# Moving the second batch's statistics and the next pair's context transpositions to earlier slots

**Profiler page.** How to read it: one execution, slowest core, us unless ns; L and a number is a source line. 1 busy time by engine, 2 the same in 40 slices (tenths; PEclk the granted TensorE clock), 3 DMA queues, 4 the chain that set the end, 5 groups by cost and what they waited for, 6 DMA issues and landing times.

```text
span 1583.7 us, 23572 instructions
## 1 busy us (share of the span) xinstructions
PE 1541.9 (97%) x8246; PEld 1266.4 (80%) x8246; DVE 1365.8 (86%) x2617; ACT 1144.7 (72%) x1483; POOL 743.9 (47%) x708
## 2 busy tenths in 40 slices
PE   7999999999999999999999999999999999999996
PEld 6878788787878878888787887878788788887875
DVE  6888998979889798897989989798897988979785
ACT  5676787777777777777767777777777777777663
POOL 4554533555444555434556335654345554444212
PEclk9999999999999999999999999999999999999998
DMA  3111110011110011110111100111100111100000
GB/s 129 59 38 35 38 35 17 24 36 39 35 40 20 18 38 35 40 35 2 39 37 38 35 23 18 37 39 35 40 14 24 38 35 40 35 3 16 17 1 4
DMA packets 21111, 50.79 MB, mean 32 GB/s; under 512 B 4185, under 2 KB 12674, under 8 KB 20610
## 3 DMA queue, kind: packets, MB, share of 16 engines
q1 hardware_dynamic: 20994, 49.29, 9.2%
HBM read 47.98 MB, written 1.17 MB: 31 GB/s over the span
## 4 chain that ended last, share of the span: by engine, by line
PE 66%; DVE 26%; issue 3%; ACT 3%; DMA 0%; POOL 0%; ACTq 0%; POOLq 0%; DVEq 0%
PE out_ps L1369 25%; PE score_ps L1369 24%; DVE p_lo L971 10%; DVE expo L1238 4%; PE bank_a L1592 3%; DVE xh_lo L996 2%; PE bank_b L1445 2%; PE bank_b L1559 2%; PE bank_a L1642 2%; DVE xt_lo L990 1%; PE bank_a L1568 1%; DVE att L1199 1%; DVE att L1191 1%; DVE att_max L1197 1%; DVE mean_var L263 1%
## 5 line engine op out<-in xcount | busy, mean ns | idle before, releaser
L895 ACT ACTIVATE expo<-score_ps 128x1024 f32<-128x1024 f32 (+1 forms) x416 | 427.7, 1028 | 242.0 <-PE score_ps L1369 238.2
L971 DVE TENSOR_TENSOR p_lo<-expo,p_hi 128x1024 fp32r<-128x1024 f32 (+1 forms) x416 | 540.9, 1300 | 12.7 <-ACT p_hi L783 12.3
L783 ACT CAST p_hi<-expo 128x1024 fp32r<-128x1024 f32 (+1 forms) x416 | 434.5, 1045 | 64.9 <-DVE expo L1238 47.4
L1238 DVE TENSOR_SCALAR expo<-expo 128x1024 f32<-128x1024 f32 (+1 forms) x416 | 334.3, 804 | 89.2 <-ACT expo L895 89.1
L290 POOL TENSOR_SCALAR ctx<-ctx,neg_mean,rstd 128x127 f32<-128x127 f32 (+1 forms) x416 | 357.3, 873 | 3.7
L1369 PE MATMUL score_ps<-q_hi,xt_hi 128*128 128x512 f32 x830 | 285.8, 425 | 0.0
L1369 PE MATMUL out_ps<-p_hi,xh_hi 128*128 128x512 f32 (+1 forms) x832 | 268.0, 403 | 17.0 <-DVE p_lo L971 14.1
L1369 PE MATMUL score_ps<-q_lo,xt_hi 128*128 128x512 f32 x830 | 259.1, 393 | 0.0
L1369 PE MATMUL out_ps<-p_lo,xh_hi 128*128 128x512 f32 (+1 forms) x832 | 258.2, 391 | 0.0
L1369 PE MATMUL out_ps<-p_hi,xh_lo 128*128 128x512 f32 (+1 forms) x832 | 257.6, 391 | 0.0
L1369 PE MATMUL score_ps<-q_hi,xt_lo 128*128 128x512 f32 x830 | 257.6, 391 | 0.0
(11 more groups left out here) (314 smaller groups left out, 1919.4 us busy)
## 6 DMA issues: line engine op xcount, KB each, us to landing
ctx<-in_ctx SPq DMA_DIRECT2D x32, 768.0 KB
shared<-recip_row SPq DMA_DIRECT2D x30, 512.0 KB, 3.6
kept_sb<-in_kept SPq DMA_DIRECT2D x1, 1412.0 KB, 5.6
shared<-in_project SPq DMA_DIRECT2D x1, 1090.0 KB, 4.9
ctx<-in_ctx SPq DMA_DIRECT2D x32, 32.5 KB
xq<-in_x SPq DMA_DIRECT2D x16, 64.0 KB, 4.0
kept_sb<-in_values SPq DMA_DIRECT2D x1, 1024.0 KB, 8.8
res<-in_x SPq DMA_DIRECT2D x16, 64.0 KB, 3.7
```

Of the source, the lines that this page charges most:

```text
L783: nc.scalar.copy(p_hi[i % P_BUFFERS][0:m, :], e_buffer(parity, i)[0:m, :]).then_inc(p_hi_ready, 1)
L895: nc.scalar.activation(e_buffer(it.parity, i)[0:m, :], score_ps[i % 2][0:m, :], ACT.Exp).then_inc(exp_ready, 1)
L971: nc.vector.tensor_tensor(p_lo[k][0:m, :], e_buffer(parity, i)[0:m, :], p_hi[k][0:m, :].bitcast(f32), ALU.subtract).then_inc(p_lo_ready, 1)
L1238: nc.vector.tensor_scalar(e, e, float(np.exp(-CLIP)), float(np.exp(CLIP)), ALU.max, ALU.min).then_inc(clipped, 1)
```

**Old kernel.**

| | before |
|---|---|
| median of 3 runs | 1587.26 us |
| the profiled execution | 1585.48 us, span 1583.7 us |
| TensorE busy | 1541.9 us (97%) |
| VectorE busy | 1365.8 us (86%) |
| ScalarE busy | 1144.7 us (72%) |
| GpSimd busy | 743.9 us (47%) |
| granted TensorE clock | 0.996 |
| chain that ended last, largest engines | PE 66%, DVE 26%, ACT 3% |

**Computes.**

```python
def reference(x, ctx, ...):
    # cross attention: latents and context are normalised, 16 heads of 64
    lat = layernorm(layernorm0(x)); c = layernorm(ctx)
    q = lat @ Wq;  k, v = split(c @ Wkv)
    attn = softmax(clip(einsum('bhnd,bhsd->bhns', q, k) * D**-0.5, -11, 11))
    x = x + (attn @ v) @ Wo + bo
    # causal self attention over 64 tokens, rotary, 16 heads with 4 key heads
    x = x + self_attention(layernorm0(x))
    # one of 8 experts per token, by argmax of the logits
    h = layernorm0(x); xhat = layernorm0(h)
    x = x + expert_out(gelu(expert_in(xhat)))[argmax(h @ Wg.T)]
    return x
```

**Change tried.** The statistics of the next pair's second batch go from slots 12, 13, 14, 18, 19 to slots 9, 10, 11, 13, 14, and their aggregation from slot 20 to slot 14. The context transpositions of the next pair's first batch go from slots 14, 15, 16, 17 to 11, 14, 16, 16, so two groups are transposed, and drained, in one slot. The query product of slot 11 uses bank a instead of bank b. The first iteration keeps its transpositions where they were and has its second query product in slot 12. The rest of the diff lets a slot hold several groups and passes the lists through the iteration.

```diff
--- before.py
+++ after.py
@@ -54,25 +54,30 @@
 
 
 XT1_SLOTS = (3, 4, 5, 6)
-XT0_SLOTS = (14, 15, 16, 17)
+XT0_SLOTS = (11, 14, 16, 16)
 XT0_BANK_A = (2,)
 Z_SLOT = 7
 QP_SLOTS = (9, 11, 22, 23)
-QP_BANK_A = (3,)
+QP_BANK_A = (1, 3)
 
 A_FRONT = [(10, "y"), (12, "h1t"), (13, "q0"), (14, "k"), (15, "v"), (20, "s0")]
 B_FRONT = [(13, "q1"), (20, "s1")]
 A_BACK = [(0, "pt0"), (2, "pv0"), (4, "wo"), (7, "xht"), (8, "ul")]
 B_BACK = [(1, "pt1"), (2, "pv1"), (10, "hot"), (12, "w2")]
 B_TILES = [(slot, f"xt1_{r}") for r, slot in enumerate(XT1_SLOTS)]
-A_PREP = ([(slot, f"xt0_{r}") for r, slot in enumerate(XT0_SLOTS) if r in XT0_BANK_A]
-          + [(slot, f"qp{r}") for r, slot in enumerate(QP_SLOTS) if r in QP_BANK_A])
-B_PREP = ([(Z_SLOT, "zt")] + [(slot, f"xt0_{r}") for r, slot in enumerate(XT0_SLOTS) if r not in XT0_BANK_A]
-          + [(slot, f"qp{r}") for r, slot in enumerate(QP_SLOTS) if r not in QP_BANK_A])
+
+def prep_uses(xt0_slots, qp_slots):
+    a = ([(slot, f"xt0_{r}") for r, slot in enumerate(xt0_slots) if r in XT0_BANK_A]
+         + [(slot, f"qp{r}") for r, slot in enumerate(qp_slots) if r in QP_BANK_A])
+    b = ([(Z_SLOT, "zt")] + [(slot, f"xt0_{r}") for r, slot in enumerate(xt0_slots) if r not in XT0_BANK_A]
+         + [(slot, f"qp{r}") for r, slot in enumerate(qp_slots) if r not in QP_BANK_A])
+    return a, b
+
+
 
 STATS0 = {0: (0, 3), 1: (3, 4), 4: (4, 8), 6: (8, 10), 7: (10, 13)}
-STATS1 = {12: (0, 2), 13: (2, 5), 14: (5, 8), 18: (8, 10), 19: (10, 13)}
-AGGR0, AGGR1 = 8, 20
+STATS1 = {9: (0, 3), 10: (3, 5), 11: (5, 7), 13: (7, 10), 14: (10, 13)}
+AGGR0, AGGR1 = 8, 14
 
 SIDE_FIRST = (1, 16)
 NORM0, NORM1 = (9, 10, 12, 13), (20, 21, 23, 24)
@@ -81,6 +86,8 @@
 A_FIRST = ([(3, "wv0"), (5, "n0"), (6, "n2"), (7, "b1")] + [(slot, f"xt1_{r}") for r, slot in enumerate((8, 9, 10, 11))])
 B_FIRST = [(3, "wv1"), (5, "n1"), (6, "n3")]
 FIRST_XT1_SLOTS = (8, 9, 10, 11)
+FIRST_XT0_SLOTS = (14, 15, 16, 17)
+FIRST_QP_SLOTS = (9, 12, 22, 23)
 FIRST_STATS0 = {6: (0, 4), 7: (4, 8), 8: (8, 13)}
 FIRST_STATS1 = {14: (0, 3), 15: (3, 6), 16: (6, 9), 17: (9, 13)}
 FIRST_AGGR0, FIRST_AGGR1 = 9, 18
@@ -109,6 +116,9 @@
         self.stats1 = FIRST_STATS1 if self.first else STATS1
         self.aggr0 = FIRST_AGGR0 if self.first else AGGR0
         self.aggr1 = FIRST_AGGR1 if self.first else AGGR1
+        self.xt0_slots = FIRST_XT0_SLOTS if self.first else XT0_SLOTS
+        self.qp_slots = FIRST_QP_SLOTS if self.first else QP_SLOTS
+        A_PREP, B_PREP = prep_uses(self.xt0_slots, self.qp_slots)
         self.norm0 = FIRST_NORM0 if self.first else NORM0
         self.order_a, self.base_a = self.uses(A_FIRST, [(back, A_BACK, 2, PAIRS), (front, A_FRONT, 1, PAIRS), (prep, A_PREP, 0, PAIRS - 1)])
         self.order_b, self.base_b = self.uses(B_FIRST, [(back, B_BACK, 2, PAIRS), (front, B_FRONT, 1, PAIRS),
@@ -214,6 +224,9 @@
 
         def tiles_of(r):
             return range(4 * r, min(4 * r + 4, TILES))
+
+        def rounds_at(it, i):
+            return [k for k, slot in enumerate(it.xt0_slots) if slot == i]
 
         def since(count, start):
 
@@ -845,8 +858,8 @@
                         nc.scalar.copy(logits[:, :], bank_a[:, 2 * PT:2 * PT + EXPERTS]).then_inc(logits_ready, 1)
                         nc.scalar.activation(hidden[:, 0, :], bank_a[:, 0:PT], ACT.Gelu, bias=b1c[:, 0:1])
                         nc.scalar.activation(hidden[:, 1, :], bank_a[:, PT:2 * PT], ACT.Gelu, bias=b1c[:, 1:2]).then_inc(a_drained, 1)
-                    if it.prep and i - 1 in QP_SLOTS:
-                        k = QP_SLOTS.index(i - 1)
+                    if it.prep and i - 1 in it.qp_slots:
+                        k = it.qp_slots.index(i - 1)
                         ps, filled, _, count = bank(it, f"qp{k}")
                         act.wait_ge(filled, count)
                         nc.scalar.copy(by_head(q_hi[1 - it.parity], k),
@@ -872,9 +885,9 @@
                             last = nc.scalar.copy(v_diag[on, :, :, on],
                                                   bank_a[on, :].rearrange("p (b k two d) -> p b k two d", b=2, k=2, two=2)[:, :, :, half, :])
                         last.then_inc(a_drained, 1)
-                    if it.prep and i - 1 in XT0_SLOTS:
-                        k = XT0_SLOTS.index(i - 1)
-                        high_t(it, f"xt0_{k}", 2 * n, 0, k)
+                    for k in rounds_at(it, i - 1):
+                        if it.prep:
+                            high_t(it, f"xt0_{k}", 2 * n, 0, k)
                     if it.front and i == 19:
                         act.wait_ge(rope_even_ready, r + 1)
                         act.wait_ge(rope_odd_ready, r + 1)
@@ -1012,11 +1025,11 @@
                     if it.tiles and i - 1 in it.xt1_slots:
                         k = it.xt1_slots.index(i - 1)
                         low_t(it, f"xt1_{k}", 2 * p + 1, 1, k)
-                    if it.prep and i - 1 in XT0_SLOTS:
-                        k = XT0_SLOTS.index(i - 1)
-                        low_t(it, f"xt0_{k}", 2 * n, 0, k)
-                    if it.prep and i - 1 in QP_SLOTS:
-                        k = QP_SLOTS.index(i - 1)
+                    for k in rounds_at(it, i - 1):
+                        if it.prep:
+                            low_t(it, f"xt0_{k}", 2 * n, 0, k)
+                    if it.prep and i - 1 in it.qp_slots:
+                        k = it.qp_slots.index(i - 1)
                         ps, _, drained, _ = bank(it, f"qp{k}")
                         dve.wait_ge(q_hi_ready, n * 4 + k + 1)
                         nc.vector.tensor_tensor(by_head(q_lo[1 - it.parity], k),
@@ -1547,11 +1560,11 @@
                             use_b(it, "zt")
                             pe.wait_ge(z_ready, n + 1)
                             nc.tensor.transpose(bank_b[:, 0:PT], zf[:, :], ident).then_inc(b_filled, 1)
-                        if it.prep and i in XT0_SLOTS:
-                            k = XT0_SLOTS.index(i)
-                            transpose_context(it, f"xt0_{k}", 2 * n, 0, k)
-                        if it.prep and i in QP_SLOTS:
-                            k = QP_SLOTS.index(i)
+                        for k in rounds_at(it, i):
+                            if it.prep:
+                                transpose_context(it, f"xt0_{k}", 2 * n, 0, k)
+                        if it.prep and i in it.qp_slots:
+                            k = it.qp_slots.index(i)
                             ps, filled, drained, count = bank(it, f"qp{k}")
                             pe.wait_ge(b_drained, it.b("zt"))
                             pe.wait_ge(drained, count - 1)
```

**After the run.** Faster: a run takes 1.5% less time than it did.

The changed kernel takes 1563.01 us (median of 4 runs, 1561.88 to 1563.42) against 1587.03 us before in the same comparison: 24.0 us less, a ratio of 0.9848 with a 95% interval of 0.9831 to 0.9865. The forecast was 1573 us with a range of 1565 to 1583.

The account below looks back on a forecast made before the run. The prediction took TensorE, nearly full and losing time to VectorE, as the bound. Three quarters to four fifths of 17 us of waits, plus 1 us, gave about 14 us saved: 1573 us, range 1565 to 1583.

Parts of the forecast that it names:

- The prediction's mechanism: Slots 16 to 25: VectorE has no slack where TensorE's low-half waits lie; the change takes about 2.5 us per iteration out.
- the place to which the work went: Work goes where VectorE idles: 1.80 us before a clip in slot 14, 1.12 us before the next drain, and slots 9 to 11.
- Its figure for what leaves the full slots: About 2.5 us less VectorE work per iteration in the saturated slots, against two waits of about 0.5 us to cover.
- 14.1 + 31 x 0.1 = 17 us are to be had: TensorE's 31 low-half waits, 14.1 us in all, each with a slower restarting matmul pair: 17 us to gain over the run.
- TensorE does the same matmuls; one insertion fewer saves about 0.1 us: TensorE's own work: matmuls unchanged, one insertion fewer, saving about 0.1 us an iteration.
- slot 12's double drain: Slot 12 drains a context and a query group before its low-half subtraction, costing VectorE and ScalarE some 0.7 us each.
- One low-half subtraction leaves slot 15: One VectorE low-half subtraction of 0.69 us moves from slot 15 to slot 12.
- I take three quarters to four fifths: Share of the 17 us of TensorE waits counted as gain, as slot 12 is tight and waits elsewhere stay.
- The way to a slower kernel: Double drains in slots 12, 17 and slot 14's aggregation: three new 0.6 us waits, 25 us against 14, 1598 us; slower 0.07.

**Why the kernel became faster by more than was forecast.**

**The main cause.** VectorE's queue was over-full from slot 18 to the next pair's slot 0, and TensorE, whose next product needs its results, waited for them. Taking five tiles of statistics and the aggregation (2.5 us) out of slots 18 to 20 gives 18.8 of the 24.0 us: with the statistics and the aggregation alone moved the kernel took 1567.32 us against 1586.1 us. With equal work that nobody reads put back in those slots, the changed kernel took 1580.41 us instead of 1563.01. Some of this is not the work itself: where these slots hold the work or the filler, one clip of each iteration runs beside a multiplication on GpSimd, and it and the next two take 1.78 + 0.68 + 0.88 us, against 0.67 + 1.23 + 0.69 us in the changed kernel. How the 18.8 us divide between the 2.5 us of work and these 0.75 us was not tested. The prediction's mechanism, VectorE relieved where it has no slack, was right, and so was the place to which the work went: slots 9, 10, 13 and 14 are as long as before within 0.01 us, though they carry 11 of the 13 statistics and the aggregation. Its figure for what leaves the full slots has a slip: the terms given for it add up to 2.3 us without the subtraction of 0.69 us that leaves slot 15, and to 3.0 us with it, and not to the stated 2.5; it is the statistics and the aggregation with both of its small terms that take 2.5 us in the timeline.

**The step that failed: "14.1 + 31 x 0.1 = 17 us are to be had".** This term was mis-sized. It took the list of TensorE's matmul waits for all that TensorE lost. By the distance between the starts of neighbouring slots, slots 18, 19, 22, 24 and the next pair's slot 1 lost 0.25 + 0.79 + 0.36 + 0.69 + 0.26 = 2.35 us an iteration against the changed kernel, about 33 us in 14. The matmul row hides part of each wait, and short waits wholly, since a matmul's end in it is modelled and lies some way past the start of the next. Timeline of TensorE in slot 22 of the kernel before:

```profile
568.98 0.62 PE L1369 MATMUL score_ps<-q_lo,xt_hi 128*128 128x512 f32 x2
569.43 0.61 PE L1369 MATMUL score_ps<-q_hi,xt_lo 128*128 128x512 f32 x2
570.10 0.73 PE L1369 MATMUL out_ps<-p_hi,xh_hi 128*128 128x512 f32 x2
570.67 0.62 PE L1369 MATMUL out_ps<-p_lo,xh_hi 128*128 128x512 f32 x2
```

Undisturbed, such pairs start 0.45 us apart. The third starts 0.67 us after the second, 0.2 us late, and the next only 0.57 us after it: over 0.3 us are gone and no wait is printed. The weight loads show what is hidden: 74 waits of 41.8 us for the low half before the change against 31 of 14.1 us in the matmul row, and 14 waits of 6.5 us for the attention probabilities that the matmul row doesn't have at all. After the change it is 4 waits of 3.0 us for the low half. The weight row in turn overstates: its two kinds make 48.3 us, where the slots lost 33. That a load can come a little late without delaying a matmul would explain it; this was not tested. The Trainium skill says in "Perfetto Trace Analysis", section "Tensor Engine Instruction (MATMUL, LD_WEIGHTS)", that the reported end of a matmul is estimated from its size and a delay of SBUF, and not observed. The trace is in line with it: the first pair above is given 0.62 us and is followed by the next 0.45 us after its start.

**"TensorE does the same matmuls; one insertion fewer saves about 0.1 us": wrong in sign.** The matmuls are the same, but their new places cost 0.66 us an iteration in slots 11 to 17, 9 us in all, with two new waits. In slot 12 the expert product needs bank b, in which the transposed context of slot 11 still lies; the bank is free when VectorE has subtracted, which waits for ScalarE's cast, and that waits until slot 12's scores have been made from the old contents of the tile that it overwrites. Before the change the group was transposed in slot 14, when these scores were long done. The wait in the timelines of ScalarE and VectorE after the change:

```profile
529.01 0.59 ACT L773 CAST xt_hi<-bank_b 128x512 fp32r<-128x512 f32 x1 [0.88 <-PE score_ps L1382]
529.63 0.69 DVE L1003 TENSOR_TENSOR xt_lo<-bank_b,xt_hi 128x512 fp32r<-128x512 f32 x1 [2.90 <-ACT xt_hi L773]
```

TensorE's product into bank b starts at 530.37 us, just after this subtraction. The prediction saw that slot 12's double drain was tight, but priced it on VectorE and ScalarE; it was TensorE that paid, 0.33 us. In slot 16 the transposition into bank a follows the value product without the 0.35 us of transposing that slot 15 had between them, and waits for the copy of `v_diag`; with the last group added the slot costs 0.45 us more, and slot 15 0.54 us less. That these waits belong to the transpositions is shown by the kernel with them alone moved; a version without them was not tried.

**"One low-half subtraction leaves slot 15": right, and worth more than it was given.** The moved transpositions, whose drains these subtractions are, end the waits of slots 18 and 19, 1.04 us an iteration. These waits stand ahead of the moved statistics in VectorE's order, and moving the statistics alone leaves the two slots at 2.98 and 3.53 us. Net of the 0.66 us the transpositions bring 6.0 us: with them alone moved the kernel took 1580.14 us against 1586.1. Three groups and a bank moved together here, so the part of the one subtraction was not isolated.

**"I take three quarters to four fifths": this discount was not needed** for the waits that the change was aimed at. Slots 18, 19 and 24 now last 2.72, 2.74 and 2.85 us, where their six pairs of matmuls at 0.45 us make 2.7, and of 74 waits of weight loads for a low half four are left. The two wrong terms work against each other, and that is why the forecast came as near as it did: 33 us of waits gone less 9 us of new cost is 24 us, where the forecast had 14. The way to a slower kernel, three new waits for low halves of 0.6 us an iteration, came true in part: there are two new waits, for banks and not for low halves, and together with the moved matmuls they cost 0.66 us.

**What to carry to other kernels.**

Size what TensorE loses by the distance between the starts of like matmuls, or by the waits of its weight loads, and not by the waits of the matmul row alone: here these were 14.1 us where 33 us could be had. Work that is moved out of an over-full stretch of a helper engine pays until each consumer of that stretch is in time: with the aggregation put back, slot 22 stayed at 3.53 us, but slot 1 went from 3.30 to 3.56 us, as its side work had less margin. Count the margin of every consumer, the side work too. Before a transposition or another write goes to an earlier slot, list what its tile and its bank are still read for there.

**What the runs showed of the hardware that was not expected.**

The two halves of the change are all but independent: 18.8 us from the statistics and aggregation alone, 6.0 us from the transpositions alone, 24.0 us together, although both act through the same queue on VectorE within one iteration of 96 us. And the same instruction of VectorE takes very different times by what GpSimd does beside it. A clip of 128x1024 takes 0.67 us as a rule, and 1.78 us in slot 21 of the kernel before, with GpSimd's multiplication beside it. Timeline of VectorE and GpSimd there:

```profile
564.14 0.67 DVE L1238 TENSOR_SCALAR expo<-expo 128x1024 f32<-128x1024 f32 x1
...
567.12 1.78 DVE L1238 TENSOR_SCALAR expo<-expo 128x1024 f32<-128x1024 f32 x1
...
```

```profile
564.96 3.39 POOL L657 TENSOR_TENSOR o_t<-o_t,shared 128x512 f32<-128x512 f32 x2 [10.26 <-DMA shared<-recip_row]
```

The Trainium skill says in "SBUF — State Buffer", section "Who interferes with whom", that VectorE in its two-port modes and GpSimd exclude each other, and that the later one is blocked until the other is done. The trace agrees for this clip: it starts inside the multiplication and ends 0.55 us after it, 567.12 + 1.78 = 568.90 against 564.96 + 3.39 = 568.35 us.

In the kernel before, 187 of the 416 clips start while a GpSimd instruction is shown as running, and 77 of them take over 0.8 us; of the other 229 none does. After the change the clip of the same tile takes 0.67 us and the next one 1.23 instead of 0.68 us, and the two multiplications take longer:

```profile
559.16 0.67 DVE L1251 TENSOR_SCALAR expo<-expo 128x1024 f32<-128x1024 f32 x1
...
562.71 1.23 DVE L1251 TENSOR_SCALAR expo<-expo 128x1024 f32<-128x1024 f32 x1 [0.54 <-ACT expo L908]
```

```profile
558.89 4.49 POOL L670 TENSOR_TENSOR o_t<-o_t,shared 128x512 f32<-128x512 f32 x2 [9.74 <-DMA shared<-recip_row]
```

Here it is the multiplication that takes most of the delay, though it is shown to start 0.27 us before the first clip, so the starts in the profile don't tell by themselves which of the two is held up. VectorE's clips take 324.2 instead of 334.3 us in the whole run, which is half of its 19.7 us less of busy time, and GpSimd takes more. With the filler in the old slots the clips are back at 334.5 us. How much of the gain this carries was not isolated.
